# A graph network's preparation stage with its loads, node stores and clears in another order

## The edit

SyncE loads the two edge lists first and waits for them before it sends X; ScalarE waits for X before it sends its weights, and the attributes' load moves to SyncE's queue. The node results are written over X's own blocks. The record store follows all ten node stores. Three batches instead of seven are placed among the node blocks (`placed`); the copy of the attributes, the filter weights, the transposes of the decoder's weights and the clears of AT and AGG (four blocks at a time) stand between the others. The ranking is cut in two around the deviations. In the loop's start the record gathers of groups 2 and 3 follow the node gathers of groups 0 and 1.

```diff
-        GS = spare[:, 4 * D:6 * D].rearrange("p (i d) -> p i d", i=2)
-        bf2r, bsum = (spare[0:33, D * i:D * (i + 1)] for i in (6, 7))
-        wf2raw, w2p = (spare[:, D * i:D * (i + 1)] for i in (8, 9))
+        bf2r, bsum = (spare[0:33, D * i:D * (i + 1)] for i in (4, 5))
+        wf2raw, w2p = (spare[:, D * i:D * (i + 1)] for i in (6, 7))
...
-            return min(BATCHES, max(0, 2 * b - 11)) if b < NB - 1 else BATCHES
+            return max(0, b - NB + 4)
...
             sp.dma_start(srci[:, :], a["src"].rearrange("(p c) -> p c", p=EP)).then_inc(s_edges, 16)
             sp.dma_start(dsti[:, :], a["dst"].rearrange("(p c) -> p c", p=EP)).then_inc(s_edges, 16)
+            sp.wait_ge(s_edges, 32)
             sp.dma_start(X[:, 0:NB - 1, :],
                          a["x"][0:(NB - 1) * P, :].rearrange("(b p) d -> p b d", p=P)).then_inc(s_x, 16)
-            sp.dma_start(dirs[:, :, :], a["edge_attr_3"].rearrange("(p c) i -> p c i", p=EP)).then_inc(s_dirs, 16)
-            sp.dma_start(rcut[:, :], a["edge_weight"].rearrange("(p c) -> p c", p=EP)).then_inc(s_dirs, 16)
             sp.wait_ge(s_xzero, 1)
             sp.dma_start(X[0:LAST, NB - 1, :], a["x"][(NB - 1) * P:N, :]).then_inc(s_x, 16)
             for i, name in enumerate(("W_in2f_s", "W_in2f_v")):
-                sp.dma_start(win[:, i, :], a["L0_gnn_" + name]).then_inc(s_raw, 16)
+                sp.dma_start(win[:, i, :], a["L0_gnn_" + name]).then_inc(s_win, 16)
+            sp.dma_start(dirs[:, :, :], a["edge_attr_3"].rearrange("(p c) i -> p c i", p=EP)).then_inc(s_dirs, 16)
+            sp.dma_start(rcut[:, :], a["edge_weight"].rearrange("(p c) -> p c", p=EP)).then_inc(s_dirs, 16)
+            sp.dma_start(attr, a["edge_attr_20"].rearrange("(p c) w -> p (c w)", p=EP)).then_inc(s_attr, 16)
+            sp.dma_start(wf2raw, a["L0_gnn_Wf2"][:, 0:D]).then_inc(s_raw, 16)
+            sp.wait_ge(s_xzero, 3)
+            for i in (0, 32):
+                sp.dma_start(bf2r[i:i + 1, :], a["L0_gnn_bf2"][0:D].rearrange("(o n) -> o n", o=1)).then_inc(s_raw, 16)
             sp.dma_start(w1raw, a["L1_gnn_W1"]).then_inc(s_raw, 16)
             sp.dma_start(w2raw[:, :], a["L1_gnn_W2"]).then_inc(s_raw, 16)
             for i in range(2):
                 sp.dma_start(wd1raw[:, i, :], a["L1_gnn_Wd1"]).then_inc(s_raw, 16)
             sp.dma_start(wd2raw[:, :, :], a["L1_gnn_Wd2"].rearrange("(j p) n -> p j n", p=P)).then_inc(s_raw, 16)
             sp.dma_start(wd3raw, a["L1_gnn_Wd3"].rearrange("(j p) n -> p j n", p=P)).then_inc(s_raw, 16)
-            sp.dma_start(wf2raw, a["L0_gnn_Wf2"][:, 0:D]).then_inc(s_raw, 16)
-            sp.wait_ge(s_xzero, 3)
-            for i in (0, 32):
-                sp.dma_start(bf2r[i:i + 1, :], a["L0_gnn_bf2"][0:D].rearrange("(o n) -> o n", o=1)).then_inc(s_raw, 16)
 
             sp.wait_ge(s_eye, 1)
             for b in range(NB):
                 at = D - b % (NB // 2) * P
                 sp.dma_start(node_dram[b * P:(b + 1) * P, D:ROW].bitcast(BF16), eye[:, at:at + HALF]).then_inc(s_dhot, 16)
-            for b in range(NB // 2):
+            for b in range(NB):
                 sp.wait_ge(s_gc, b + 1)
-                sp.dma_start(node_dram[b * P:(b + 1) * P, 0:D], GS[:, b % 2, :]).then_inc(s_gout[b % 2], 16)
+                sp.dma_start(node_dram[b * P:(b + 1) * P, 0:D], X[:, b, :]).then_inc(s_gout, 16)
             sp.wait_ge(s_rec, 2)
+            sp.wait_ge(s_moved, 2)
             sp.dma_start(rec_dram[1:E + 1, :].rearrange("(p c) w -> p c w", p=EP), REC[:, :, :]).then_inc(s_recs, 16)
             sp.dma_start(rec_dram[0:1, :], rec0[:, :]).then_inc(s_recs, 16)
-            for b in range(NB // 2, NB):
-                sp.wait_ge(s_gc, b + 1)
-                sp.dma_start(node_dram[b * P:(b + 1) * P, 0:D], GS[:, b % 2, :]).then_inc(s_gout[b % 2], 16)
-
-            for i in range(2):
-                sp.wait_ge(s_gout[i], 16 * (NB // 2))
+            sp.wait_ge(s_gout, 16 * NB)
...
         @block.scalar
         def _(act):
-            act.dma_start(attr, a["edge_attr_20"].rearrange("(p c) w -> p (c w)", p=EP)).then_inc(s_attr, 16)
+            act.wait_ge(s_x, 32)
             act.wait_ge(s_xzero, 2)
...
             act.wait_ge(s_var, 1)
             act.wait_ge(s_const, 1)
             act.activation(std[:, :], mv[:, :, 1], ACT.Sqrt, bias=k["epsc"][:, 0:1]).then_inc(s_std, 1)
-            act.wait_ge(s_raw, 16 * 11)
-            act.copy(w2p.rearrange("p (k h f) -> p h f k", k=2, h=2),
-                     wf2raw.rearrange("p (h f k) -> p h f k", h=2, k=2)).then_inc(s_w2, 1)
-            act.copy(bsum[0:33, :].rearrange("p (k h f) -> p h f k", k=2, h=2),
-                     bf2r[0:33, :].rearrange("p (h f k) -> p h f k", h=2, k=2)).then_inc(s_bias, 1)
-            act.wait_ge(s_w2, 1)
-            act.copy(w2u[:, :], w2p).then_inc(s_w2, 1)
-            act.wait_ge(s_bias, 1)
-            act.wait_ge(s_xzero, 5)
-            act.copy(bias3[0:33, :], bsum[0:33, :]).then_inc(s_bias, 1)
-            for n, dst in enumerate((k["w1T"][:, :, :].rearrange("p c n -> p (c n)"), None,
-                                     k["wd3T"][:, 0, :], k["wd3T"][:, 1, :])):
-                act.wait_ge(s_wt, n + 1)
-                if dst is not None:
-                    act.copy(dst, psW[:, :]).then_inc(s_wtc, 1)
-                else:
-                    act.copy(k["w2T"][:, :], psW[:, 0:SW])
-                    act.copy(k["wd1T"][:, :], psW[:, P:2 * P])
-                    act.copy(k["wd2T"][:, :], psW[:, 2 * P:4 * P]).then_inc(s_wtc, 1)
+            act.wait_ge(s_norm2, 1)
+            act.activation(norm[:, :], gain[:, :], ACT.Sqrt).then_inc(s_norm, 1)
             act.wait_ge(s_ln, 1)
...
-            def clear_counts(b):
-                act.activation(AT[:, b, :], spread(onesf[:, 0:1], 1, HALF), ACT.Copy, scale=0.0)
+            def move_attributes():
+                act.wait_ge(s_attr, 16)
+                act.copy(REC[:, :, 0:RBF], attr.rearrange("p (c w) -> p c w", w=RBF)).then_inc(s_moved, 1)
+
+            def filter_weights():
+                act.wait_ge(s_raw, 16 * 9)
+                act.copy(w2p.rearrange("p (k h f) -> p h f k", k=2, h=2),
+                         wf2raw.rearrange("p (h f k) -> p h f k", h=2, k=2)).then_inc(s_w2, 1)
+                act.copy(bsum[0:33, :].rearrange("p (k h f) -> p h f k", k=2, h=2),
+                         bf2r[0:33, :].rearrange("p (h f k) -> p h f k", h=2, k=2)).then_inc(s_bias, 1)
+                act.wait_ge(s_w2, 1)
+                act.copy(w2u[:, :], w2p).then_inc(s_w2, 1)
+                act.wait_ge(s_bias, 1)
+                act.wait_ge(s_xzero, 5)
+                act.copy(bias3[0:33, :], bsum[0:33, :]).then_inc(s_bias, 1)
+
+            def turned_weights(n):
+                act.wait_ge(s_wt, n + 1)
+                if n == 0:
+                    act.copy(k["w1T"][:, :, :].rearrange("p c n -> p (c n)"), psW[:, :]).then_inc(s_wtc, 1)
+                elif n == 1:
+                    act.copy(k["w2T"][:, :], psW[:, 0:SW])
+                    act.copy(k["wd1T"][:, :], psW[:, P:2 * P])
+                    act.copy(k["wd2T"][:, :], psW[:, 2 * P:4 * P]).then_inc(s_wtc, 1)
+                else:
+                    act.copy(k["wd3T"][:, n - 2, :], psW[:, :]).then_inc(s_wtc, 1)
+
+            def clear(buffer, b):
+                flat = buffer[:, 4 * b:4 * b + 4, :].rearrange("p b d -> p (b d)")
+                act.activation(flat, spread(onesf[:, 0:1], 1, flat.shape[1]), ACT.Copy, scale=0.0)
...
                 if b + 1 < NB:
                     turned(b + 1)
                 act.wait_ge(s_g, b + 1)
-                if b >= 2:
-                    act.wait_ge(s_gout[b % 2], 16 * (b // 2))
-                act.mul(GS[:, b % 2, :], psG[:, b % 2, :], float(C) ** -0.5).then_inc(s_gc, 1)
-                if b < NB - 1:
-                    for n in range(placed(b - 1), placed(b)):
-                        scale_lanes(n)
+                act.mul(X[:, b, :], psG[:, b % 2, :], float(C) ** -0.5).then_inc(s_gc, 1)
+                for n in range(placed(b - 1), placed(b)):
+                    scale_lanes(n)
+            move_attributes()
+            scale_lanes(3)
+            filter_weights()
+            scale_lanes(4)
+            act.wait_ge(s_row, 1)
+            act.copy(blkt[:, 1:NTF + 2], psR[0:1, 0:NTF + 1]).then_inc(s_blkt, 1)
+            for n in range(4):
+                scale_lanes(5 + n)
+                turned_weights(n)
             act.wait_ge(s_pos, 1)
             act.wait_ge(s_moved, 1)
-            for n in range(placed(NB - 2), BATCHES):
-                scale_lanes(n)
-                for b in range(SB * (n - placed(NB - 2)) // (BATCHES - placed(NB - 2)),
-                               SB * (n + 1 - placed(NB - 2)) // (BATCHES - placed(NB - 2))):
-                    clear_counts(b)
-                if n == placed(NB - 2):
-                    act.wait_ge(s_row, 1)
```

(66 more changed lines are left out.)

## The program it belongs to

```python
h = relu(layernorm(x))
# first layer: sj, vj are rows of the source node table, W a filter from the edge attributes
xs = h[:, :C] @ W_in2f_s / sqrt(C);  xv = einsum('nci,cf->nfi', h[:, C:], W_in2f_v) / sqrt(C)
sj, vj = xs[dst], xv[dst]
W = (shifted_softplus(edge_attr_20 @ Wf1 + bf1) @ Wf2 + bf2) * edge_weight[:, None]
agg = segment_sum(products of sj, vj, edge direction and W, src)
x = x + layer0(agg)                     # dense layers W1, softplus, W2
h = relu(layernorm(x))
h = relu(gcn_conv(h, W1, b1));  z = gcn_conv(h, W2, b2)
x = x + decoder(z)                      # Wd1, Wd2, Wd3
```

## Where the time went without the edit

| What | Value |
|---|---|
| median of three executions | 834.11 us |
| profiled execution, its own time | 834.24 us |
| its span in the trace | 832.5 us |
| busy: PE / DVE / ACT / POOL | 680.9 / 607.3 / 520.4 / 418.8 us |
| 10 to 20 us: busy PE / DVE / ACT / POOL | 0.00 / 0.00 / 0.00 / 0.00 us of 10 |
| 80 to 90 us: busy PE / DVE / ACT / POOL | 0.00 / 0.00 / 0.00 / 0.00 us of 10 |
| 120 to 130 us: busy PE / DVE / ACT / POOL | 7.45 / 10.00 / 9.34 / 9.16 us of 10 |
| DMA rate, 0 to 10, 10 to 20, 20 to 30 us | 160, 188, 155 GB/s |

### Its profile

How to read it: one execution, slowest core, us unless ns; L and a number is a source line. 1 busy time by engine, 2 the same in 40 slices (tenths; PEclk the granted TensorE clock), 3 DMA queues, 4 the chain that set the end, 5 groups by cost and what they waited for, 6 DMA issues and landing times. The chain is left out here.

```text
span 832.5 us, 19534 instructions
## 1 busy us (share of the span) xinstructions
PE 680.9 (82%) x5495; PEld 499.3 (60%) x5572; DVE 607.3 (73%) x1698; ACT 520.4 (63%) x1457; POOL 418.8 (50%) x462
## 2 busy tenths in 40 slices
PE   0155375329999999999999999999999988999998
PEld 0045364227777677777677676777777766684433
DVE  1892386138898888989898888898888878876003
ACT  0255389247878787788777777878778756271120
POOL 1220064656777767776677776776777713400000
PEclk9998699559999999999999999999999999999999
DMA  7524100055454546454545545454645946400003
GB/s 173 170 79 156 77 15 1 15 184 174 147 163 157 162 157 186 145 179 145 174 151 168 176 144 169 150 179 140 190 149 170 129 66 182 100 1 0 1 0 123
DMA packets 33293, 104.98 MB, mean 126 GB/s; under 512 B 7901, under 2 KB 14416, under 8 KB 33016
## 3 DMA queue, kind: packets, MB, share of 16 engines
q0 software_dynamic: 21024, 82.40, 34.0%
q1 hardware_dynamic: 10560, 19.86, 7.9%
q10 hardware_dynamic: 1682, 2.39, 1.1%
HBM read 91.81 MB, written 9.54 MB: 122 GB/s over the span
## 5 line engine op out<-in xcount | busy, mean ns | idle before, releaser
L728 POOL DMA_INDIRECT loop_rec<-rec_dram,loop_stage x192 | 188.5, 982 | 110.9 <-DVE loop_stage L861 57.4
L999 PE MATMUL loop_psA<-loop_prod,loop_shot 128*64 128x128 f32 x2604 | 204.4, 277 | 25.6 <-DVE loop_prod L905 19.4
L788 ACT ACTIVATE loop_shot<-loop_hot,loop_rec 128x64 f32<-128x64 f32 x744 | 197.1, 337 | 28.6 <-DVE loop_hot L864 27.8
L734 POOL DMA_INDIRECT loop_node<-node_dram,loop_rec x186 | 179.5, 965 | 56.7 <-issue 50.9
L999 PEld LDWEIGHTS loop_psA<-loop_prod,loop_shot 128*64 128x64 f32 x2604 | 159.7, 137 | 76.7 <-issue 60.3
L892 DVE SCALAR_TENSOR_TENSOR loop_along<-loop_node,loop_rec,loop_along 128x128 f32<-128x128 f32 x372 | 103.2, 346 | 38.1 <-ACT loop_along L795 38.1
L905 DVE TENSOR_TENSOR loop_prod<-loop_psW,loop_node 128x384 f32<-128x384 f32 x186 | 101.8, 547 | 0.0
L901 DVE TENSOR_TENSOR loop_prod<-loop_psW,loop_node 128x256 f32<-128x256 f32 x186 | 78.1, 420 | 21.3 <-PE loop_psW L989 10.2
L985 PE MATMUL loop_psW<-bias,ones 128*128 128x512 f32 x186 | 89.4, 481 | 2.3 <-DVE loop_hr L883 1.9
L999 PE MATMUL loop_psA<-loop_prod,loop_hot 128*64 128x128 f32 x372 | 80.7, 299 | 0.0
L999 PE MATMUL loop_psN<-loop_node,loop_khot 128*128 128x128 bf16 (+1 forms) x295 | 65.5, 282 | 12.5 <-issue 12.5
(11 more groups left out here) (247 smaller groups left out, 1160.7 us busy)
## 6 DMA issues: line engine op xcount, KB each, us to landing
end_swap<-AT SPq DMA_DIRECT2D x2, 1600.0 KB, 13.6
loop_rec<-rec_dram,loop_stage POOLq DMA_INDIRECT x192, 2.6
loop_node<-node_dram,loop_rec POOLq DMA_INDIRECT x186
rec_dram<-sort_REC SPq DMA_DIRECT2D x1, 2656.2 KB
node_dram<-AGG SPq DMA_DIRECT2D x10, 256.0 KB, 2.0
sort_X<-in_x_dram SPq DMA_DIRECT2D x1, 2304.0 KB
end_X<-in_x_dram SPq DMA_DIRECT2D x1, 2304.0 KB
out_dram<-end_YO SPq DMA_DIRECT2D x9, 256.0 KB, 2.0
```

Of the source, the lines that this page charges most:

```text
L728: pool.indirect_dma_start(out=rec[:, q, j, :], out_offset=None, in_=rec_dram, in_offset=bass.IndirectOffsetOnAxis(ap=stage[:, q, j:j + 1], ...
L734: pool.indirect_dma_start(out=node[:, q, j, :], out_offset=None, in_=node_dram, in_offset=bass.IndirectOffsetOnAxis(ap=rec[:, q, j, DST:DS ...
L788: last = act.activation(shot[:, p, j, c, :], hot[:, p, j, :], ACT.Copy, scale=rec[:, q, j, CO + c:CO + c + 1])
L999: return pe.matmul(dst, left, right, start=False, stop=False, skip_group_check=True)
```

## Forecast, written ahead of the run

The prediction took loads, then ScalarE, as the limit ahead of the edge loop, with the loop's own pace unchanged. It summed 834 - 42 (preparation) - 7 (loop's start) = 785 us, range 775 to 797.

## Measured

The edit saved 4.7% of the run time.

The changed kernel took 795.6 us (median of four, 790.3 to 796.98) where the kernel before took 834.05 us: a ratio of 0.9534, 95% interval 0.9481 to 0.9587. The profiled execution is the shortest of the four, 790.30 us with a span of 788.5, so its trace shows about 5 us more gain than the median.

A forecast was written before the change was run, and what follows sets the result against it.

The forecast's parts named there:

- ScalarE's preparation work ending 42 us sooner: Stage ahead of the edge loop: ScalarE's work ends near 105 us instead of 147.7, 42 us saved.
- the loop's start being 7 us shorter: Loop's start: first node gather begins after six gathers of 1.25 us, not twelve, about 7 us saved.
- VectorE was to start on the edge lists near 5 us: Ahead of the loop: with 0.17 MB loaded alone and first, VectorE starts near 5 us instead of 24.43.
- the forecast 20: Ahead of the loop: after VectorE's 14.3 us chain, statistics come near 20 us instead of 38.72.
- without the 10.69 us stall they need about 9 us: ScalarE's seventeen weight loads, ahead of the node blocks: about 9 us, with the 10.69 us stall gone.
- X had landed some 5 us sooner than forecast: Load of X after the lists: about 2.5 MB at some 180 GB/s, landing about when VectorE's chain ends.
- the forecast 31: ScalarE's first normalised block: near 31 us instead of 54.67, with deviations near 30.
- ten blocks and three batches were to take 24 us of ScalarE: ScalarE's node blocks: ten blocks about 20 us and three batches 4.
- a similar, shorter one: ScalarE's node blocks: a second, shorter store wait after the 15.44 us one, also removed by writing over X.
- Forecast 49 us: ScalarE after the node blocks: attributes 3.0, filter weights 3.4, transposes 3, fourteen batches 19, AT clears 11 to 13, AGG 8.7.
- The rival that the loads, now in a row, hold ScalarE's first normalised block until after 83 us: Ahead of the loop: ScalarE's 75 us of work end later than before, time 838 us; slower given 0.02.

## Review

### Why the prediction was right, and where its sum missed

The prediction was 785 us, 775 to 797, from ScalarE's preparation work ending 42 us sooner and the loop's start being 7 us shorter; the kernel took 795.6 us, 38.5 less than before where 49 less was forecast. The direction and the mechanism held; the sum was 10 us too generous, and the step that missed most is ScalarE's work on the node blocks, whose waits for TensorE it put at nothing.

**The main cause.** The edge loop was not touched in its pace: from the first product to the last node gather every kernel of this study took 484.6 to 485.9 us. The gain is that the loop starts earlier (first product at 137.98 instead of 179.66 us), because ScalarE, which sets the end of the preparation, comes to its first node block 21.1 us earlier (33.55 instead of 54.67) and needs 12.3 us less from there to the end of the preparation, and because the first node rows are gathered sooner. The largest share that one part gave alone is that of ScalarE's 15.44 us wait for a node store that was queued behind the 2.7 MB record store and took 22.7 us to land instead of 2.0. With the node results written over X and the record store put last, and nothing else changed, the kernel took 818.48 us beside 833.8: 15.3 of the 38.5 us. With the earlier loads added to that it took 812.89 us beside 836.95, 24.1 us less than before and so 8.7 more. The changed kernel with the old loop start, which adds the order of weights, batches and clears, took 805.55 beside 833.8, 28.3 us less in all, 4.2 more. The loop's start is the remaining 10.2. These shares depend on the order in which the parts are added: the loads gave 3.9 us alone and cost 14.5 when taken out of the changed kernel, and the stores were not taken out of it.

**Edge lists alone and first.** VectorE was to start on the edge lists near 5 us and did at 4.57; the statistics came at 17.82, before the forecast 20. Before, the second list was waited for until 24.43 us while X and the attributes were moving. The Trainium skill, page "DMA: Bandwidth & Descriptors", section "Issuing engines are not separate DMA queues", says that transfers begun by different engines run on the same 16 DMA engines and interleave; the lists at 4.57 us alone and at 24.43 with the others agree. With all the loads put back in their old order the changed kernel took 810.06 us, 14.5 more.

**The weight loads' stall.** ScalarE issues seventeen weight loads ahead of its first work, and in the kernel before it was held 10.69 us at two of them. The step "without the 10.69 us stall they need about 9 us" failed. The stall came back as 5.45 and 4.82 us at the last three loads, and the seventeen took from 14.74 to 31.4 us. That X had landed some 5 us sooner than forecast, an error the other way, hid most of it by luck: the first normalised block came at 33.55 instead of the forecast 31.

**The node blocks.** The step that failed by most: ten blocks and three batches were to take 24 us of ScalarE and took 29.5 (33.55 to 63.09). Its waits for TensorE there add up to 8.5 us and had been put at nothing; the rest, 21.0 us, was less than forecast. The two longest are 2.52 and 4.53 us, as a batch's matmuls stand in TensorE's order ahead of the next block's transposes (the first wait) and of the last block's products with the input weights (the second). The forecast had called a second wait in the kernel before "a similar, shorter one" for a store; the trace has one store wait only, and the waits behind it, 5.35 and 3.47 us, were for TensorE and so had a counterpart after the change. A batch's twenty matmuls took 1.73 us in the changed kernel's first batch, one each 0.087 us at a granted clock of 1.00 (51.5 to 53.5 us); in the second they follow each other at 0.16 us where the clock was 0.50 (58 to 60 us).

**The rest of ScalarE's work.** Forecast 49 us, measured 51.2 (63.09 to 114.30), with 4.5 us of short waits. In all the preparation ended 33.4 us sooner in the trace, not 42. A separate run shows that clearing AGG in pieces brought nothing: with one clear at the end the gain was 38.6 us. The kernel with one clear and the one with the old loop start, whose preparation is otherwise the same, sent their first gather at 119.18 and 119.37 us instead of 115.94, with lower granted clocks of TensorE on the way (0.57 and 0.71 instead of 1.00 from 52 to 56 us). The trace is of the shortest execution, 790.3 us; the median stands 5 us above it, and whether it was late in the same place is not shown.

**What the forecast left out.** It put a price on the copies and transposes of the weights and none on their place. With the loads as before their place was worth nothing. In the kernel before with the stores alone changed, where the weights stand ahead of the node blocks, the first normalised block came at 54.90 us and the first gather at 133.31; in the changed kernel with the old loads, where they stand among the batches, the block came at 48.04 and the gather at 133.98, as the work moved back took up what the earlier block had gained. With the loads early it was worth 6.4 us (first gather at 125.76 with loads and stores changed, against 119.37 in the changed kernel with the old loop start): in the old order 7.7 us of waits for the weights and the attributes stood ahead of the node blocks, whose first came at 49.04 instead of 33.35. By the medians it is 4.2 us, taken on two chips, and the intervals of the two ratios overlap (0.9668 to 0.9733 and 0.9629 to 0.9706), so this share rests on the traces. The number of batches among the node blocks and the ranking cut in two changed with that order and were not tried apart.

**The loop's start.** Forecast 7 us, in the trace 8.3 (30.33 to 22.04 us from first gather to first product). Undoing it alone cost 10 us by the medians (805.55 us), 7.8 of them in that stretch. Between the two traces the preparation and the end were 3.4 and 3.6 us longer as well, at lower granted clocks; what makes up the other 2 us of the medians is not shown.

**The rival that the loads, now in a row, hold ScalarE's first normalised block until after 83 us** did not come near: the block came at 33.55 us.

### What to carry to other kernels

A small store that frees a buffer must not be queued behind a large one: look for the longest landing time of a group of equal stores, not the median. An earlier input is worth only what the engine behind it can use; look which work had been filling the old wait, and move that work behind the point that now comes early, or most of the gain stays there. When small parts are summed on one engine, count its waits for the partner engine as well as its own busy time.

### What was not expected of the hardware

The last stretch of the same program, from the last node gather to the end, took 165.5 us at a mean granted clock of 1.00, 167.9 at 0.98 and 172.0 at 0.95, with the same 752 matmuls. In the kernel with the loads alone the gain of 7.9 us at the first product was down to 3.6 us at the end of the same trace. Such differences between kernels of equal work are as large as the smaller parts of this change. And ScalarE's queue was held for 5.45 us at two loads of 0.5 KB and for 4.82 us at one of 256 KB, while the DMA engines moved 135 GB/s (21 to 26.5 us); with the loads in the same order but the weights ahead of the node blocks, ScalarE waited until 34.93 us for the 1.7 MB of attributes, sent on SyncE's queue. Which transfer held the issue stays open.
